# Two waits of one instruction change places: the scan of the state's difference

## The chip, the cores and the metric

One core of one Trainium2 chip runs the whole program. The metric is the device time of one execution in microseconds, the median of several runs; lower is better. The engines are TensorE (PE, matrix products), VectorE (DVE), ScalarE (ACT), GpSimd (POOL) and SyncE (SP); each has its own sequencer and instruction stream, and they meet at semaphores.

## What is computed

The reference takes 2500 nodes with 256 features and adds a graph network with three layers, a linear attention and, at the end, a recurrence over the nodes. Only the recurrence matters here:

```python
def step(carry, xs):
    h, c = carry
    xi_t, xf_t, xg_t, xo_t = xs
    i_t = sigmoid(xi_t + h @ V_i)
    f_t = sigmoid(xf_t + h @ V_f)      # not used in the result
    g_t = tanh(xg_t + h @ V_c)
    o_t = sigmoid(xo_t + h @ V_o)
    c_new = h * c + i_t * g_t
    h_new = o_t * tanh(c_new)
    return ((h_new, c_new), h_new)
```

The states h and c have 256 values, and the 2500 steps depend on each other.

## The kernel before

The program has 1519 lines and is written engine by engine: each engine has its own list of instructions, and every order between engines is a wait on a counting semaphore (`wait_ge`) against a value that grows by one with each step. What comes before the recurrence (up to some 718 us of the span) is not touched.

**The recurrence in chunks.** The 2500 positions are cut into 32 chunks (CH) of 80 steps (L), which run side by side: one step handles all 32 chunks, with the state held as 128 partitions x 64 columns (two halves of 256, 32 chunks each). A chunk doesn't know the state that it starts with, so the chunks are run in rounds: each round starts with the states that the neighbours ended with in the round before. Round 0 runs 72 steps, which are called not full (`full` is false). Then come full rounds of 80 steps each; in this execution there are three, 240 full steps. A full round gives TensorE the change of h only: TensorE adds up the product of V with the old h (`preload_old`, L1425), which it can do ahead of time, and the product of V with the difference new h minus old h (`add`, L1439), which it can do only when the new h is there.

**One full step, engine by engine.**

- TensorE waits for `new_done`, makes twelve small products with the difference (L1439: c's gate first, then the input's, then the output's), copies the next step's gates from SBUF into PSUM by a product with the identity (L1416), waits for `h_kept`, and adds the products of V with the old h (L1425, 24 of them); the last one raises `preloaded`.
- ScalarE makes the tanh of c's gate (L601), the sigmoid of the input gate (L603, raises `gi_done`), the sigmoid of the output gate (L606) and, once the new c is there, the tanh of c with its sign turned (L608, raises `tc_done`).
- VectorE multiplies h and c (L1074, raises `hc_done`), and makes the new c by a scan over pairs, which is a product and an addition in one instruction (L1078, raises `c_done`). It puts the old h with its sign turned beside it (L1086, raises `old_set`). A second scan (L1089) makes the difference of new and old h from the output gate, the tanh of c and the old h, and raises `new_done`. Then it writes the new h in float32 (L1095, raises `h_f32`), waits for `preloaded`, and writes it once more in the row that the next round reads (L1098, raises `h_kept`).

In a not-full step there is no old h: the product L1094 stands in the place of L1086 and L1089 and waits for `tc_done` alone.

**What sets the order.** VectorE's instructions are issued in the order of the program. The steps are unrolled by eight (UN), and a round is a loop over ten such blocks, so VectorE has a branch at every eighth step. The scan L1078 waits for `gi_done` (L1076, ScalarE's) and then for `hc_done` (L1077, VectorE's own). The scan L1089 waits for `old_set` (L1087, VectorE's own) and then for `tc_done` (L1088, ScalarE's).

Of the kernel before, what the change touches and what calls it, by code (L numbers as in the profile page):

```python
# [14 lines left out]
def graph_layer_kernel(nc, x, src, dst, W0, b0, W1, b1, W2, b2, Wf, bf, Wqkv, Wout, gamma,  # L15
# [68 lines left out]
    with ctx:  # L84
# [3 lines left out]
        def sem(name):  # L88
            return ctx.enter_context(nc.semaphore(name))
# [145 lines left out]
        def chunks(ap, o, shift=0):  # L235

            return ap.rearrange("p (k c) o -> p k c o", k=KH)[:, :, 1 - shift:CH + 1 - shift, o]
# [25 lines left out]
        S = {n: sem(n) for n in names}  # L263
# [366 lines left out]
        def _(dve):  # L630
# [327 lines left out]
            def hot_rows(p):  # L958

                c0, w = CHUNKS[p % NC]  # L960

                def body(t, rows, first, last):
                    n = p * ET + t
                    dve.wait_ge(S["gen_edges", p // NC], (t + (p % NC * ET + 1)) * 32)
                    nc.vector.tensor_scalar(gen_col[0:rows, :], gen_dst[0:rows, :], -float(c0), None, ALU.add) \
                        .then_inc(S["gen_cols"], 1)
                    dve.wait_ge(S["gen_cols"], n + 1)
                    nc.vector.tensor_scalar(gen_hot[0:rows, 0:w], gen_iota[0:rows, 0:w], gen_col[0:rows, 0:1],
                                            None, ALU.is_equal).then_inc(S["gen_hots"], 1)

                edge_tiles(dve, body)
# [73 lines left out]
            def gate_rests(m, first, b):  # L1045

                dve.wait_ge(S["g_stored"], m + 1)
                nc.vector.scalar_tensor_tensor(out=gate_columns(first, b, 1), in0=gate_sums(b),  # L1048
                                               scalar=gcol[:, b // KH, b % KH:b % KH + 1],
                                               in1=gate_columns(first, b, 0), op0=ALU.add, op1=ALU.subtract) \  # L1050
                    .then_inc(S["g_rest"], 1)
# [12 lines left out]
            def kc(ap):  # L1064
                return ap.rearrange("p (k c) -> p k c", k=KH)

            def body(r, j, u, full, gates_of=None):
                n = r * L + j * UN - SKIP
                now, new = u % 2, (u + 1) % 2
                h_in = before[:, :, :, ds(j * UN + u, 1)].rearrange("p k c t -> p k (c t)")  # L1070
                h_out = behind[:, :, :, ds(j * UN + u, 1)].rearrange("p k c t -> p k (c t)")
                kept = rows_h[:, :, ds(j * UN + (u + 1), 1), 1:].rearrange("p k t c -> p k (t c)")
                dve.wait_ge(S["h_f32"], n + (u + 1))
                nc.vector.scalar_tensor_tensor(out=kc(terms[:, :, 1]), in0=h_in, scalar=-1.0, in1=kc(cell[:, now]),  # L1074
                                               op0=ALU.mult, op1=ALU.mult).then_inc(S["hc_done"], 1)
                dve.wait_ge(S["gi_done"], n + (u + 1))  # L1076
                dve.wait_ge(S["hc_done"], n + (u + 1))  # L1077
                nc.vector.tensor_tensor_scan(pairs[:, new].rearrange("p n o -> p (n o)"),  # L1078
                                             factors.rearrange("p n o -> p (n o)"),
                                             terms.rearrange("p n o -> p (n o)"),  # L1080
                                             0.0, ALU.mult, ALU.add).then_inc(S["c_done"], 1)
                if gates_of is not None and 1 <= u <= GB:
                    gate_rests(j * GB + (u - 1), gates_of, u - 1)
                if full:
                    m = (r - 1) * L + j * UN
                    nc.vector.tensor_scalar(old_h, kept, -1.0, None, ALU.mult).then_inc(S["old_set"], 1)  # L1086
                    dve.wait_ge(S["old_set"], m + (u + 1))  # L1087
                    dve.wait_ge(S["tc_done"], n + (u + 1))  # L1088
                    nc.vector.tensor_tensor_scan(news[:, new], factors_h.rearrange("p n o -> p (n o)"),  # L1089
                                                 terms_h.rearrange("p n o -> p (n o)"),  # L1090
                                                 0.0, ALU.mult, ALU.add).then_inc(S["new_done"], 1)
                else:
                    dve.wait_ge(S["tc_done"], n + (u + 1))
                    nc.vector.tensor_tensor(chunks(new_h[new], 1), go, tc, ALU.mult).then_inc(S["new_done"], 1)  # L1094
                nc.vector.tensor_tensor(h_out, go, tc, ALU.mult).then_inc(S["h_f32"], 1)  # L1095
                if full:
                    dve.wait_ge(S["preloaded"], m + (u + 1))
                nc.vector.tensor_tensor(kept, go, tc, ALU.mult).then_inc(S["h_kept"], 1)  # L1098

            def steps(r, first, end, full):  # L1100
                lo, hi = first // UN, end // UN
                if not full:
                    with dve.Fori(lo, hi - 1) as j:
                        for u in range(UN):
                            body(r, j, u, False, j * UN + UN)
                    for u in range(UN):
                        body(r, hi - 1, u, False, 0)
                    return
                with dve.Fori(lo, hi) as j:
                    for u in range(UN):  # L1110
                        body(r, j, u, True)
# [408 lines left out]
```

## Time and profile before

| | us |
|---|---|
| median of three runs | 1374.91 |
| lowest, highest | 1371.24, 1375.74 |
| the profiled execution's own time | 1375.86 |
| its span, first to last instruction | 1374.2 |
| TensorE matmul busy in the span | 1190.9 (87%) |
| VectorE busy | 826.6 (60%) |
| ScalarE busy | 412.2 (30%) |
| mean granted TensorE clock | 0.76 of full |

Busy time of TensorE counts pipelined products whose ends are modelled, so 87% is not an engine at its limit. The chain is the sequence of work that ended last, followed back from the last instruction; what isn't on it costs nothing as long as it stays off it.
### The profile page before, as it was taken

To read this page: it belongs to the slowest core of one execution; us is meant where nothing else is said; L and a number is where in the kernel's file an instruction comes from. 1 tells how busy PE (TensorE), PEld (TensorE's weight loads), DVE (VectorE), ACT (ScalarE), POOL (GpSimd) and SP (SyncE) were. 2 spreads that over 40 slices of the span, in tenths; PEclk is the share of its full clock that TensorE was granted. 3 is DMA by queue.
4 is the path that set the end of the run, shared out by engine and by line. 5 is a ranking of instruction groups with operands and counts; after the bars stand their busy time and mean duration, and the time that the engine had idled before them with its cause. 6 is when DMAs were issued, how large, how long until landed. Compare 5 with 4: busy or idle time off the path is not lost.

```text
span 1374.2 us, 40416 instructions
## 1 busy us (share of the span) xinstructions
PE 1190.9 (87%) x14495; PEld 814.5 (59%) x14495; DVE 826.6 (60%) x2694; ACT 412.2 (30%) x1673; POOL 25.8 (2%) x47
## 2 busy tenths in 40 slices
PE   4878896689999999999988888799978999789985
PEld 2446644554444444444556666688877888678874
DVE  5557789975332323221567666766666777677775
ACT  2223425720011001100035444333333333333331
POOL 1013000000000000000000000000000000000000
PEclk9988996579999999999989988655555555555555
DMA  6000000000000000000010000000000000000002
GB/s 198 1 1 1 1 0 16 1 1 1 0 8 8 0 0 0 0 0 0 0 47 1 0 0 1 3 0 0 0 1 2 0 0 0 3 1 0 0 0 77
DMA packets 14755, 12.97 MB, mean 9 GB/s; under 512 B 2168, under 2 KB 14428, under 8 KB 14684
## 3 DMA queue, kind: packets, MB, share of 16 engines
q1 hardware_dynamic: 14684, 11.99, 2.9%
q8 instruction: 48, 0.79, 0.2%
q14 instruction: 23, 0.19, 0.0%
HBM read 9.43 MB, written 2.56 MB: 9 GB/s over the span
## 4 chain that ended last, share of the span: by engine, by line
PE 48%; DVE 31%; ACT 13%; issue 7%; DVEq 1%; DMA 0%; ACTq 0%
PE bank L1352 19%; PE bank L1167 9%; DVE Yp L1078 8%; DVE Yp L1089 7%; PE bank L1439 6%; DVE rz L927 5%; ACT Yp L608 5%; ACT Yp L603 4%; PE bank L1398 4%; PE bank L1372 4%; ACT Yp L601 3%; PE bank L1252 1%; PE bank L1416 1%; DVE AT L1048 1%; PE bank L1198 1%
## 5 line engine op out<-in xcount | busy, mean ns | idle before, releaser
L1352 PE MATMUL bank<-AT,Yp 128*128 (+2 forms) x1200 | 258.0, 376 | 2.4 <-DVE Yp L886 2.4
L1439 PE MATMUL bank<-Yp,rz 128*128 128x32 f16 x3744 | 155.0, 187 | 83.8 <-DVE Yp L1089 63.4
L1425 PE MATMUL bank<-Yp,rz 128*128 (+1 forms) x2880 | 204.5, 191 | 0.0
L1352 PEld LDWEIGHTS bank<-AT,Yp 128*128 (+1 forms) x1200 | 117.4, 98 | 144.3 <-issue 10.5
L1439 PEld LDWEIGHTS bank<-Yp,rz 128*128 128x128 f16 x3744 | 125.4, 103 | 127.6 <-DVE Yp L1089 89.0
L1416 PE MATMUL bank<-AT,ident_h 128*128 (+1 forms) x1878 | 200.0, 225 | 1.1 <-DVE AT L1048 1.1
L1425 PE MATMUL bank<-Yp,Wd 128*128 (+1 forms) x2880 | 199.7, 188 | 0.0
L1078 DVE TENSOR_TENSOR_SCAN Yp<-Yp 128x128 f32<-128x128 f32 x312 | 132.4, 425 | 106.4 <-ACT Yp L603 102.8
L1425 PEld LDWEIGHTS bank<-Yp,rz 128*128 128x128 f16 x2880 | 178.1, 104 | 7.4 <-issue 0.2
L1425 PEld LDWEIGHTS bank<-Yp,Wd 128*128 128x128 f16 x2880 | 181.4, 106 | 0.0
L1416 PEld LDWEIGHTS bank<-AT,ident_h 128*128 128x128 f16 x1878 | 147.6, 106 | 19.1 <-DVE AT L1048 1.5
L1089 DVE TENSOR_TENSOR_SCAN Yp<-Yp 128x132 f16<-128x132 f32 x240 | 103.8, 433 | 74.3 <-ACT Yp L608 74.3
L601 ACT ACTIVATE Yp<-bank 128x64 f32<-128x64 f32 x312 | 71.1, 228 | 231.9 <-PE bank L1439 231.5
L1006 DVE SCALAR_TENSOR_TENSOR tmp<-bank,scale,rz 128x512 f32<-128x512 f32 (+1 forms) x30 | 20.9, 737 | 188.2 <-PE bank L1352 188.2
L1167 PE MATMUL bank<-Wcat,hT 128*128 128x512 f32 (+1 forms) x320 | 124.9, 546 | 3.9 <-DVE X L894 3.9
L608 ACT ACTIVATE Yp<-Yp 128x64 f32<-128x64 f32 x312 | 82.1, 263 | 121.5 <-DVE Yp L1078 121.5
L573 ACT ACTIVATE hT<-tmp 128x512 f32<-128x512 f32 (+1 forms) x30 | 18.7, 624 | 301.1 <-DVE tmp L1017 300.7
L1167 PEld LDWEIGHTS bank<-Wcat,hT 128*128 128x128 f32 x320 | 56.8, 189 | 71.2 <-issue 38.5
L1074 DVE SCALAR_TENSOR_TENSOR Yp<-AT,Yp 128x64 f32<-128x64 f32 x312 | 82.2, 263 | 8.4 <-issue 5.5
L1398 PE MATMUL bank<-hT,Wcat 128*128 (+1 forms) x240 | 79.2, 462 | 1.6 <-DVE AT L1048 0.9
L1095 DVE TENSOR_TENSOR AT<-Yp 128x64 f32 (+1 forms) x312 | 77.4, 248 | 0.0
L606 ACT ACTIVATE Yp<-bank 128x64 f32<-128x64 f32 x312 | 73.3, 235 | 0.0
(195 smaller groups left out, 1296.6 us busy)
## 6 DMA issues: line engine op xcount, KB each, us to landing
out<-X SPq DMA_DIRECT2D x4, 512.0 KB
X<-in_x SPq DMA_DIRECT2D x3, 640.0 KB, 6.0
Wcat<-in_L_gnn_Wf SPq DMA_DIRECT2D x4, 256.0 KB, 4.2
AT<-in_L_mix_Wqkv SPq DMA_DIRECT2D x1, 768.0 KB, 8.5
Wcat<-in_L_gnn_W SPq DMA_DIRECT2D x3, 256.0 KB, 5.1
Wd<-in_L_gnn_W SPq DMA_DIRECT2D x3, 256.0 KB, 5.7
AT<-in_src SPq DMA_DIRECT2D x1, 640.0 KB
AT<-in_dst SPq DMA_DIRECT2D x1, 640.0 KB
```

The lines of the kernel that those rows point to most:

```text
L601: nc.scalar.activation(factors[:, :, 1], ps[2 + u % 2][:, 0:GW], ACT.Tanh)
L608: nc.scalar.activation(tc, cell[:, (u + 1) % 2].rearrange("p (k c) -> p k c", k=KH), ACT.Tanh, scale=-1.0).then_inc(S["tc_done"], 1)
L1074: nc.vector.scalar_tensor_tensor(out=kc(terms[:, :, 1]), in0=h_in, scalar=-1.0, in1=kc(cell[:, now]), op0=ALU.mult, op1=ALU.mult).then_inc ...
L1078: nc.vector.tensor_tensor_scan(pairs[:, new].rearrange("p n o -> p (n o)"), factors.rearrange("p n o -> p (n o)"), terms.rearrange("p n o ...
L1089: nc.vector.tensor_tensor_scan(news[:, new], factors_h.rearrange("p n o -> p (n o)"), terms_h.rearrange("p n o -> p (n o)"), 0.0, ALU.mult ...
L1095: nc.vector.tensor_tensor(h_out, go, tc, ALU.mult).then_inc(S["h_f32"], 1)
L1167: ins = nc.tensor.matmul(bank[:, off:off + w.shape[2]], hT[:, k, col(t)], w[:, k, :], start=(k == 0), stop=(k == KH - 1))
L1352: ins = nc.tensor.matmul(ps[base + k][:, 0:w], lhs, rhs, start=start and part == 0, stop=stop and part == 1)
L1398: ins = nc.tensor.matmul(ps[6 + b % 2][:, 0:CH * UN].rearrange("p (c t) -> p c t", t=UN), Ucat[:, k, col(b)], hT[:, k, :].rearrange("p (c ...
L1416: nc.tensor.matmul(ps[2 * g + u % 2][:, 0:GW], ident_h[:, :], part, start=q == 0, stop=False, skip_group_check=True)
L1425: ins = nc.tensor.matmul(bank[:, o:o + CH], w[:, k, col(b)], rows_h[:, k, ds(row, 1), first:first + CH] .rearrange("p t c -> p (t c)"), st ...
L1439: ins = nc.tensor.matmul(bank[:, o:o + CH], Vhi[:, k, col(b)], chunks(new_h[u % 2], 1, shift)[:, k], start=False, stop=k == KH - 1, skip_g ...
```

## The change

The two waits in front of the scan L1089 change places. The semaphores, the values waited for and the number of instructions in the source stay as they are; so does every other line. In the not-full step nothing changes.

```diff
                 if full:
                     m = (r - 1) * L + j * UN
                     nc.vector.tensor_scalar(old_h, kept, -1.0, None, ALU.mult).then_inc(S["old_set"], 1)
+                    dve.wait_ge(S["tc_done"], n + (u + 1))
                     dve.wait_ge(S["old_set"], m + (u + 1))
-                    dve.wait_ge(S["tc_done"], n + (u + 1))
                     nc.vector.tensor_tensor_scan(news[:, new], factors_h.rearrange("p n o -> p (n o)"),
                                                  terms_h.rearrange("p n o -> p (n o)"),
                                                  0.0, ALU.mult, ALU.add).then_inc(S["new_done"], 1)
```

## Rows read from the trace of the kernel before

**Rows 1.** The page: the chain's shares by engine, and the second scan's group.

```profile
PE 48%; DVE 31%; ACT 13%; issue 7%; DVEq 1%; DMA 0%; ACTq 0%
...
L1089 DVE TENSOR_TENSOR_SCAN Yp<-Yp 128x132 f16<-128x132 f32 x240 | 103.8, 433 | 74.3 <-ACT Yp L608 74.3
```

**Rows 2.** Chain of waits, full steps, in time order: start us, us, what.

```profile
1101.81 0.27 ACT Yp L608
1102.08 0.03 issue
1102.11 0.02 DVEq L1088
1102.13 0.04 issue
1102.17 0.44 DVE Yp L1089
...
1102.66 0.31 PE bank L1439 x4
...
1102.99 0.13 ACT Yp L601
1103.12 0.22 ACT Yp L603
1103.34 0.02 issue
1103.37 0.44 DVE Yp L1078
...
1104.19 0.45 DVE Yp L1089
```

**Rows 3.** Single lines: xcount, ns min/median/max, first and last start.

```profile
L1077 DVEq EVENT_SEMAPHORE  x312: 21/21/21, 717.8 to 1350.3; - x156
...
L1088 DVEq EVENT_SEMAPHORE  x240: 21/21/21, 866.7 to 1351.3; - x120
...
L1086 DVE TENSOR_SCALAR Yp<-Yp x240: 169/172/178, 866.2 to 1350.9; 128x64 f32 x120
...
L603 ACT ACTIVATE Yp<-bank x312: 221/223/233, 718.0 to 1350.3; 128x64 f32<-128x64 f32 x156
...
L608 ACT ACTIVATE Yp<-Yp x312: 259/263/271, 718.7 to 1351.0; 128x64 f32<-128x64 f32 x156
```

**Rows 4.** Chain of waits, not-full step, at the tanh.

```profile
781.02 0.27 ACT Yp L608
781.29 0.02 issue
781.31 0.25 DVE Yp L1094
```

**Rows 5.** VectorE's timeline, full step: start us, us, line, operation.

```profile
1101.69 0.17 DVE L1086 TENSOR_SCALAR Yp<-Yp 128x64 f32 x1
...
1102.64 0.22 DVE L1098 TENSOR_TENSOR Yp<-Yp 128x64 f32 x1
```

**Rows 6.** VectorE's timeline at a loop's end.

```profile
913.23 0.43 DVE L1089 TENSOR_TENSOR_SCAN Yp<-Yp 128x132 f16<-128x132 f32 x1 [0.32 <-ACT Yp L608]
...
914.55 0.42 DVE L1078 TENSOR_TENSOR_SCAN Yp<-Yp 128x128 f32<-128x128 f32 x1
```

**Rows 7.** Table of waits, full steps: us in total, times, longest.

```profile
DVE Yp L1074 <- issue: 3.5, 17, 0.3
```

**Rows 8.** TensorE's timeline around the new products' start.

```profile
1102.30 0.19 PE L1425 MATMUL bank<-Yp,Wd 128*128 x1
1102.66 0.51 PE L1439 MATMUL bank<-Yp,rz 128*128 128x32 f16 x12 [0.17 <-DVE Yp L1089]
```

**Rows 9.** Full steps as one stretch: busy by engine, then PEclk.

```profile
core 0: us, PE busy (x) PEld busy (x) DVE busy (x) ACT busy (x) POOL busy (x), PEclk, DMA share, GB/s
866.70:1352.00 485.30, 421.42 (x10038) 376.05 (x10038) 338.89 (x1444) 173.20 (x956) 0.00 (x0) 0.50 0.00 1
```

## The prediction

> **What bounds the kernel now.** I read the page first: the chain that ended last is 48% TensorE, 31% VectorE, 13% ScalarE and 7% "issue", with a small entry of its own for VectorE's sequencer, DVEq [rows 1]. No engine is simply full; the time is a relay. So I opened the chain of waits inside the stage that the diff touches, the full steps of the scan [rows 2]. One step there goes: TensorE's first four products with the new difference (0.31 us), ScalarE's two functions (0.13 and 0.22), VectorE's first scan L1078 (0.44), ScalarE's tanh of c, L608 (0.27), VectorE's second scan L1089 (0.44), and round again. The second scan starts at 1102.17 and the next one at 1104.19, so a step takes 2.02 us, and it has no spare time on this path: each piece starts where the one before it lands. The edited line lies on it.
>
> The reader is to look at the joints. From L603 to the scan L1078 the joint is one "issue" piece: 1103.34 to 1103.37, 0.03 us. From L608 to the scan L1089 it is three: issue 0.03, DVEq L1088 0.02, issue 0.04, together 1102.08 to 1102.17, some 0.09 to 0.10 us [rows 2]. An instruction of VectorE's sequencer stands between the tanh and the scan.
>
> Which wait is it? Both scans have two waits. For each, one sequencer instruction is recorded, EVENT_SEMAPHORE, on the line of the wait that is written second: L1088 240 times, L1077 312 times [rows 3]. I read from its times what it waits for. The last one of L1088 starts at 1351.3. The last old copy (L1086) starts at 1350.9 and takes 0.17, so it is over at 1351.07; the last tanh starts at 1351.0 and takes 0.26, so it is over at 1351.26. The instruction went off with the tanh: it waits for tc_done. The last one of L1077 starts at 1350.3, while L603, the source of that scan's first wait, starts at 1350.3 and takes 0.22, and so was not over: this one waits for hc_done, the second wait. So, twice: **the wait written first travels with the scan, and the one written second becomes a sequencer instruction in front of it.** In L1077's case the late signal is the first and costs 0.03 us; in L1088's the late signal is the second and costs 0.10. A third witness is the not-full step. Its product L1094 has tc_done as its only wait, from the same tanh: L608 over at 781.29, L1094 at 781.31, 0.02 to 0.03 us [rows 4].
>
> **The change, part by part.** Nothing is added or removed; the two waits trade places.
>
> *The tanh's wait.* It now travels with the scan, the position that costs 0.03 instead of 0.10: 0.07 us less from the end of L608 to the start of L1089. The full steps are 240, one L1089 each [rows 1], three rounds of 80. 240 x 0.07 = 16.8 us. The bounds of this term: the chain's two-decimal pieces allow 0.06 to 0.07, so 14.4 to 16.8; nothing in the rows gives more than the whole joint, 0.10, or 24. I take 0.07, since L1094 is released by the very same signal, and the timeline's starts and durations (L608 1101.81 + 0.26 = 1102.07, scan 1102.17) read 0.10 as the present joint.
>
> *The old copy's wait.* It becomes the sequencer instruction. The copy starts at 1101.69 and takes 0.17 [rows 5], so it is over at 1101.86. Through the same three-piece joint (0.10) the scan is ready to be released at 1101.96. The tanh ends at 1102.07. Cost nothing, hidden by the tanh, with 0.11 us to spare. If that cover were gone, the scan would start 0.10 behind the copy.
>
> *What is queued behind it.* On VectorE these are the products L1095 and L1098, the step's h x c (L1074), and at every eighth step the loop's branch. They now pass the sequencer while the scan still waits. In an ordinary step that buys nothing: the two products follow the scan by fixed distances. At a loop's end it does. There the scan started at 913.23 and the next L1078 at 914.55, 1.32 us later [rows 6]; in the ordinary step the same distance is 1102.17 to 1103.37, 1.20 [rows 2]. The difference is issue: the sequencer takes the branch only after it was let go by the tanh, and L1074 is late. The waits put 3.5 us over 17 times on that [rows 7], idle of the engine, of which only what lies beyond 1.20 us counts on the path. With nine inner loop ends in the first round at about 0.12, that is 9 x 0.12 = 1.1 us; in later rounds the steps show next to none. The sequencer now lets the scan go at 1101.96 instead of 1102.17, 0.21 earlier in the step, while the scan itself starts only 0.07 earlier: the branch gains 0.14 on the scan, more than the 0.12 it is late by. I take 1.0 of it; bounds 0 and 1.1.
>
> *What is late next.* Three neighbours could take the gain. TensorE: its last old product starts at 1102.30 and the new ones at 1102.66 [rows 8], an idle 0.17 us even when the pipelined ends are counted; 0.07 fits, and TensorE's own work in a step starts from the scan too and moves with it. L1098's wait for `preloaded`: those products end at 1102.30 + 0.19 = 1102.49, L1098 starts at 1102.64 [rows 5, 8], 0.15 of room, 0.08 afterwards; if it were gone, L1098 would be late, but the chain doesn't pass through it. TensorE's clock is 0.50 of full in the whole stage, the lower of its two levels, 1.2 GHz [rows 9]; denser steps give it no further to fall.
>
> **Sum.** 16.8 + 1.0 = 17.8 us. The profiled execution took 1375.86 (span 1374.2 and 1.7 around it): 1375.86 - 17.8 = 1358.1. It lies 0.95 above the median of the runs, by which the sum would be 1357.1. I forecast 1357.5. What no run can tell from no change is about 0.3%, 4 us.
>
> **A rule weighed.** The joint of L1088 is three times that of a travelling wait [rows 2, 4]. The Trainium skill's Perfetto Trace Analysis (Per-engine timelines) says that VectorE's instructions wait in a queue of their own while the sequencer reads on, and that a sequencer-only instruction holds the sequencer until its semaphores are there; by that rule, the joint falls to the travelling one's 0.03. Against this change speaks the Trainium skill's VectorE: DVE Perf Modes (The DRAIN you can't avoid): chained copies took the same time with a semaphore after each as with one at the end, so a wait costs nothing extra. By that rule the sum would be 0 and the time that of the second case below.
>
> **Rivals.**
> *No change, 1371 to 1376 us.* A satisfied wait has to be handled somewhere, and the cost may come from there being two, whichever is late: the joint would be 0.10 in both orders. For it: every L1089 has the same two waits before and after. Against it: L1078 has two waits as well and a joint of 0.03 [rows 2]. That the change doesn't do what it says, the waits being assigned by something other than their order, ends at the same time. 5 in 100.
>
> *Half the gain, 1362 to 1369.* TensorE takes part of it back: a step of 2.02 would come down only to where TensorE's work fills it, at 1.97 to 2.00. The modelled ends leave 0.17, so it would need records that are 0.1 us too early, in every step. 4 in 100.
>
> *Slower, about 1383.* Both waits become sequencer instructions, since the two waits' kinds (another engine's, VectorE's own) no longer fit the scan: one more piece of 0.02 and part of an issue piece, 0.03 to 0.04 each step, 240 x 0.035 = 8.4 us more. It decides as soon as L1087 and L1088 both show 240 such instructions. Against it: L1078 carries another engine's semaphore already, with VectorE's own in front, the very pair in the new order [rows 3]. 2 in 100.
>
> **Chances.** The forecast has 89 in 100. Its range: a gain of 14.4 + 0 gives 1361.5 and one of 16.8 + 1.1 gives 1358.0, each 0.95 less by the median; the whole joint's 24 us would need a scan that starts as the tanh ends, which no row shows; the runs of before spread from 1371.2 to 1375.7, 3.7 below the median and 0.8 above it, which moves each end. 1353.5 to 1362. Faster by over 0.3%: 89 + 4, so 93. Within: 5. Slower: 2.
>
> **What would show it.** After: L1088 still records 240 sequencer instructions, now going off at the copy's end, before the tanh's; no DVEq L1088 in the chain; idle ahead of L1089 down from 74.3 us, 0.31 each [rows 1], to about 58, 0.24 each; starts of L1089 1.95 apart; at the first round's loop ends L1089 to L1078 1.20 instead of 1.32. Wrong would be: a joint still at 0.10 (the order doesn't matter), or a joint of 0.03 with steps longer than 1.95, the excess then standing as idle of L601 or as a later L1439, which names TensorE.

## The result, and the profile after

The changed kernel takes 1368.83 us (median of 22 runs, 1361.71 to 1373.25) against 1372.47 for the kernel before (22 runs). The ratio is 0.9972, 95% interval 0.9961 to 0.9983: 3.8 us less, between 2.3 and 5.4. The forecast was 1357.5, with 1353.5 to 1362 as its range. The kernel got faster, but by about a fifth of what was forecast. The time is off by 11.3 us; the gain is off by more, 3.8 in place of 17.8, since the 22 runs of the kernel before have a median 2.4 us below that of the three runs that the forecast started from.

The page of the changed kernel, its span and the group of the second scan (the group's idle time was 74.3 us [rows 1], and 58 was expected):

```profile
span 1370.1 us, 40256 instructions
...
L1089 DVE TENSOR_TENSOR_SCAN Yp<-Yp 128x132 f16<-128x132 f32 x240 | 103.7, 432 | 71.3 <-ACT Yp L608 71.2
```

The span fell from 1374.2 to 1370.1 us and the instructions from 40416 to 40256, 160 fewer, although the diff removes none. Those 160 point to the cause. Single lines of the changed kernel (xcount, ns min/median/max, first and last start in us):

```profile
L1088 DVEq ALU_OP  x160: 40/40/40, 1022.7 to 1347.2; - x160
L1088 DVEq EVENT_SEMAPHORE  x80: 21/21/21, 864.5 to 1019.7; - x80
```

Against [rows 3], which has 240 semaphore instructions on L1088, the reader sees two kinds of steps. The first 80, round 1, have the semaphore instruction. The 160 of rounds 2 and 3 have none; in its place stands a register addition of 40 ns. The kernel before had the same additions, one line higher (its trace, the line L1087):

```profile
L1087 DVEq ALU_OP  x160: 40/40/40, 1028.9 to 1350.7; - x160
```

They compute m + (u + 1), the value that `old_set` is waited for. In round 1 m is j * UN, and j * UN + (u + 1) is a row number that the step needs anyway; no addition is recorded for it. In the later rounds m has a round's offset and the sum has to be made. Before, it was made ahead of both waits, beside other work. After, the tanh's wait is written first, the addition follows, and the old copy's wait comes behind it. The chains of waits of the changed kernel show what each kind costs. Round 1:

```profile
907.42 0.27 ACT Yp L608
907.70 0.02 issue
907.72 0.44 DVE Yp L1089
```

Round 2:

```profile
1103.61 0.27 ACT Yp L608
1103.88 0.03 issue
1103.91 0.04 DVEq L1088
1103.95 0.04 issue
1103.99 0.44 DVE Yp L1089
```

In round 1 the joint is one piece, 0.02 to 0.03 us, as forecast. In round 2 it has three pieces again, and the middle one has grown from 0.02 [rows 2] to 0.04: 0.11 to 0.12 in all. The medians over a round, from the end of L608 to the start of L1089, are 0.101 us before the change, 0.033 in round 1 of the changed kernel and 0.120 in its rounds 2 and 3. The addition is the first instruction behind `wait tc_done`, so it is the addition that waits for the tanh, and the scan is left with `old_set`.

The distances between the starts of all L1089 in both traces, added up by kind of step (us). A loop end is a step with a branch of VectorE in it, an inner step is any other within a round:

| | before | after | change |
|---|---|---|---|
| round 1, 70 inner steps | 140.99 | 136.17 | -4.8 |
| round 1, 9 loop ends | 19.11 | 19.10 | 0.0 |
| round 2, 70 inner steps | 141.08 | 142.15 | +1.1 |
| round 2, 9 loop ends | 18.21 | 18.31 | +0.1 |
| round 3, 70 inner steps | 141.03 | 142.24 | +1.2 |
| round 3, 9 loop ends | 18.25 | 18.98 | +0.7 |
| between the rounds, 2 | 5.98 | 5.64 | -0.3 |
| first to last L1089 | 484.64 | 482.59 | -2.0 |

An inner step of round 1 takes 1.945 us in place of 2.015, those of rounds 2 and 3 take 2.03.

### The profile page after: what moved, and what is told of

Its sections match the earlier page's. It is cut to its first block, busy times and chain, and to the rows that moved or that the text cites. A ratio compares the mean times of both kernels' runs of the same rounds, so it can differ in the third digit from the quotient of the medians.

```text
span 1370.1 us, 40256 instructions
## 1 busy us (share of the span) xinstructions
PE 1188.6 (87%) x14495; PEld 813.7 (59%) x14495; DVE 828.0 (60%) x2694; ACT 411.7 (30%) x1673; POOL 25.5 (2%) x47
## 4 chain that ended last, share of the span: by engine, by line
PE 48%; DVE 31%; ACT 13%; issue 7%; DVEq 1%; DMA 0%; ACTq 0%
PE bank L1352 19%; PE bank L1167 9%; DVE Yp L1078 8%; DVE Yp L1089 7%; PE bank L1439 6%; DVE rz L927 5%; ACT Yp L608 5%; ACT Yp L603 4%; PE bank L1398 4%; PE bank L1372 4%; ACT Yp L601 3%; PE bank L1252 1%; PE bank L1416 1%; DVE AT L1048 1%; DVE AT L818 1%
## 5 line engine op out<-in xcount | busy, mean ns | idle before, releaser
L1078 DVE TENSOR_TENSOR_SCAN Yp<-Yp 128x128 f32<-128x128 f32 x312 | 132.4, 424 | 106.1 <-ACT Yp L603 102.4
L1089 DVE TENSOR_TENSOR_SCAN Yp<-Yp 128x132 f16<-128x132 f32 x240 | 103.7, 432 | 71.3 <-ACT Yp L608 71.2
L608 ACT ACTIVATE Yp<-Yp 128x64 f32<-128x64 f32 x312 | 81.9, 262 | 122.1 <-DVE Yp L1078 122.1
L1074 DVE SCALAR_TENSOR_TENSOR Yp<-AT,Yp 128x64 f32<-128x64 f32 x312 | 82.3, 264 | 9.2 <-issue 6.9
L1095 DVE TENSOR_TENSOR AT<-Yp 128x64 f32 (+1 forms) x312 | 77.5, 248 | 0.0
```

The costliest lines, as they stand in the source:

```text
L608: nc.scalar.activation(tc, cell[:, (u + 1) % 2].rearrange("p (k c) -> p k c", k=KH), ACT.Tanh, scale=-1.0).then_inc(S["tc_done"], 1)
```

## The experiments

**The addition taken away.** The counts of `old_set` and `preloaded` start L - SKIP = 72 higher, which makes m + (u + 1) the n + (u + 1) that the step already uses. `e1_one_count` has the new order, `e2_one_count_old_order` the old one.

```diff
-            dve.sem_inc(S["h_kept"], 1)
+            dve.sem_inc(S["h_kept"], 1); dve.sem_inc(S['old_set'], L - SKIP); dve.sem_inc(S['preloaded'], L - SKIP)
...
                     dve.wait_ge(S["tc_done"], n + (u + 1))
-                    dve.wait_ge(S["old_set"], m + (u + 1))
+                    dve.wait_ge(S["old_set"], n + (u + 1))
...
-                    dve.wait_ge(S["preloaded"], m + (u + 1))
+                    dve.wait_ge(S["preloaded"], n + (u + 1))
```

> The new order of waits, but the counts of old_set and preloaded start 72 higher, so that both waits use the value n + (u + 1) that the other waits of the step have in a register already; no addition is left at L1088. Theory A (in rounds 2 and 3 the value m + (u + 1) needs a register addition of its own, which stands between the two waits, takes the tanh's wait and holds the sequencer): all 240 joints from L608 to L1089 are 0.03 us, steps 1.945 apart in all three rounds, 240 x 0.07 = 16.6 us less than before, of which the loop ends may keep about 2: 1356 to 1359 us, ratio to before 0.988 to 0.990. Rival B (something else about the later rounds, whatever the register holds): round 1 stays at 0.03 and rounds 2 and 3 at 0.12, time as after the change, 1367 to 1370.

Measured: 1359.54 us, ratio to before 0.989 (0.9869 to 0.9911), half a us above the expected range. The single lines L1088 and L1089 of this kernel, and what its second scan sat idle for:

```profile
L1088 DVEq EVENT_SEMAPHORE  x240: 21/21/21, 865.6 to 1337.5; - x120
...
L1089 DVE TENSOR_TENSOR_SCAN Yp<-Yp x240: 431/433/435, 865.8 to 1337.7; 128x132 f16<-128x132 f32 x120
...
  ACT Yp L608: 57.8, 240
```

57.8 us of idle in 240 steps is 0.24 each, the number forecast. First to last L1089 is 471.9 us, 12.7 less than before, and the inner steps take 1.947, 1.946 and 1.947 us in the three rounds: 14.3 us less over 210 of them. The 27 loop ends gave none of it; their sum rose from 55.6 to 57.3 us. Rival B falls.

> The same higher counts with the old order, old_set first and tc_done second. Theory A: the joint is 0.10 in all 240 steps, L1088 records 240 semaphore instructions, and the time is that of before within 0.2% (1371 to 1375), since the addition was never on the path there. If the counts themselves were worth time (a rival cause for whatever e1 gains), this run is faster than before by the same amount as e1.

Measured: 1373.98 us, ratio 1.0006 (0.9987 to 1.0026); idle ahead of L1089 74.0 us, first to last L1089 486.1. The counts by themselves are worth nothing; with them in place, the order is worth all of it.

**The addition put where there was none.** `e3_register_in_all` starts both counts 5 higher and waits for m + (u + 6), so that round 1 has no register ready either.

```diff
-            dve.sem_inc(S["h_kept"], 1)
+            dve.sem_inc(S["h_kept"], 1); dve.sem_inc(S['old_set'], 5); dve.sem_inc(S['preloaded'], 5)
...
-                    dve.wait_ge(S["old_set"], m + (u + 1))
+                    dve.wait_ge(S["old_set"], m + (u + 6))
...
-                    dve.wait_ge(S["preloaded"], m + (u + 1))
+                    dve.wait_ge(S["preloaded"], m + (u + 6))
```

> The new order, with both counts started 5 higher and waited for at m + (u + 6), a value that no other instruction of the step has in a register, so that round 1 needs the addition as well. Theory A: the addition at L1088 is recorded 240 times, the joint is 0.12 in all 240 steps, steps are 2.03 apart in round 1 too; against before 240 x 0.02 = 4.6 us more, 1376 to 1379, ratio 1.002 to 1.005. Rival B: round 1 keeps its 0.03 and the time is that of after the change, 1367 to 1370.

Measured: 1375.96 us, ratio 1.0022 (1.0005 to 1.0039): the same reordering, now slower than before. Single lines, and a step of round 1 in the chain of waits:

```profile
L1088 DVEq ALU_OP  x240: 40/40/40, 857.4 to 1347.8; - x120
...
  ACT Yp L608: 78.7, 240
```

```profile
899.87 0.27 ACT Yp L608
900.14 0.03 issue
900.16 0.04 DVEq L1088
900.20 0.04 issue
900.25 0.44 DVE Yp L1089
```

Round 1's joint is now the three-piece one, 0.12, and its inner steps take 2.034 us.

**The addition moved.** `e4_hoist` has the kernel after the change, its values and its order; a wait that is always met makes the sum ahead of the old copy.

```diff
-                    m = (r - 1) * L + j * UN
+                    m = (r - 1) * L + j * UN; dve.wait_ge(S['h_kept'], m + (u + 1))
```

> The new order and the old counts; a wait that is always met, h_kept against m + (u + 1), stands ahead of the old copy, so that the same addition is made before the old copy and not between the two waits. The value waited for is unchanged, only the place of the addition moves. Theory A: the joint is 0.03 in all 240 steps, time as e1 within 2 us (1356 to 1360). Rival (the cost is that of waiting against a fresh register, not that of the place): rounds 2 and 3 stay at 0.10 to 0.12 and the time at 1367 to 1370.

Measured: 1354.66 us, ratio 0.9873 (0.9839 to 0.9906). L1088 again has 240 semaphore instructions, idle ahead of L1089 is 57.7 us, first to last L1089 470.9. A step of round 2 in its chain:

```profile
1100.83 0.27 ACT Yp L608
1101.10 0.02 issue
1101.12 0.44 DVE Yp L1089
```

Same addition, same register, one instruction more per step, and the whole gain: it is the place that costs, not the register. It fell below the expected 1356 to 1360 by little more than a us; the ranges of its runs and of e1's overlap.

**One wait alone.** `e6_one_wait`, on top of e1, moves the old copy and its wait ahead of the first scan.

```diff
+                if full:
+                    nc.vector.tensor_scalar(old_h, kept, -1.0, None, ALU.mult).then_inc(S["old_set"], 1)
                 dve.wait_ge(S["gi_done"], n + (u + 1))
                 dve.wait_ge(S["hc_done"], n + (u + 1))
+                if full:
+                    dve.wait_ge(S["old_set"], n + (u + 1))
...
-                    nc.vector.tensor_scalar(old_h, kept, -1.0, None, ALU.mult).then_inc(S["old_set"], 1)
                     dve.wait_ge(S["tc_done"], n + (u + 1))
-                    dve.wait_ge(S["old_set"], n + (u + 1))
```

> e1_one_count with the old copy L1086 and its wait moved ahead of the first scan (L1078), so that the second scan waits for tc_done alone. Theory A (a wait that is met early and stands in front costs nothing on the path): the joint is 0.03 us as in e1, inner steps 1.945 apart, time that of e1 within 0.3%, at loop ends up to 0.15 us more each since the copy now stands between the late L1074 and L1078. Rival (a second wait costs a few hundredths of a us even where it is met early): the joint is shorter than in e1 and the time lower.

Measured: 1363.81 us, ratio 0.9927 (0.9908 to 0.9946). In this kernel the second scan is L1091:

```profile
1101.25 0.27 ACT Yp L608
1101.52 0.02 issue
1101.55 0.45 DVE Yp L1091
```

The joint is as in e1, so a second wait that is met early and stands in front of the scan costs nothing on the path. First to last L1091 is 474.0 us, 2.1 more than in e1. The inner steps are the same, 1.946; the loop ends sum to 59.6 us against 57.3, which is where the copy now stands behind the late L1074. So the place of the copy costs, not the number of waits. The medians' difference, 4.3 us, is more than the 0.3% that was expected.

**The loop ends.** The forecast had 1.0 us of gain there, and the table shows none. A loop end of the changed kernel in round 1, from the chain of waits:

```profile
909.37 0.27 ACT Yp L608
909.65 0.02 issue
909.67 0.07 DVE Yp L1089
909.74 0.28 issue
910.02 0.10 DVE AT L1095
910.12 0.01 issue
910.14 0.07 DVE Yp L1098
910.21 0.24 issue
910.45 0.06 DVEq L1109
910.51 0.06 issue
910.57 0.06 DVEq L1074
910.63 0.05 issue
910.67 0.28 DVE Yp L1074
...
911.04 0.43 DVE Yp L1078
```

From L1089 to L1078 it takes 1.37 us, where it took 1.32 [rows 6] and 1.20 was forecast. The chain leaves the scan and runs over VectorE's sequencer (L1109 is the loop; the branch itself is not among these pieces). By the sequencer's records, the branch starts 0.50 us behind the scan's start; before it was 0.43. So it didn't come earlier with the freed sequencer, and measured from the tanh it didn't move at all: 0.10 + 0.43 and 0.03 + 0.50. My thought was that it waits for `preloaded`, TensorE's products with the old h, since L1098's wait stands between the scan and the branch. `e7_high_half`, on top of e1, leaves out half of these products, at the price of a less exact result.

```diff
-                        for w in (Vhi, Vlo):
+                        for w in (Vhi,):
```

> e1_one_count without the low halves of the weights in TensorE's products with the old h (12 of 24 products of each full step are left out, so the result is less exact), which lets preloaded come some 0.3 us earlier in each step. Theory A for the loop ends (VectorE's sequencer stands at L1098 until preloaded is met, and only then takes the branch, so that the branch is tied to TensorE's old products and not to the tanh): the branch starts 0.26 to 0.30 us after the scan at every loop end in place of 0.50, the loop-end steps fall to 1.95 to 2.03, inner steps stay at 1.945; 3 to 4 us less than e1. Rival (the branch is tied to the scan or the tanh): it stays at 0.50 and the loop-end steps at 2.03 to 2.24.

Measured: 1352.62 us, two runs, ratio 0.9852 (0.9817 to 0.9888); first to last L1089 467.4 against e1's 471.9. VectorE's timeline at the same loop end, e1 having 1.40 us from L1089 to L1078 (910.81 to 912.21):

```profile
902.60 0.43 DVE L1089 TENSOR_TENSOR_SCAN Yp<-Yp 128x132 f16<-128x132 f32 x1 [0.24 <-ACT Yp L608]
902.95 0.24 DVE L1095 TENSOR_TENSOR AT<-Yp 128x64 f32 x1
903.06 0.22 DVE L1098 TENSOR_TENSOR Yp<-Yp 128x64 f32 x1
903.36 0.26 DVE L1074 SCALAR_TENSOR_TENSOR Yp<-AT,Yp 128x64 f32<-128x64 f32 x1
903.78 0.42 DVE L1078 TENSOR_TENSOR_SCAN Yp<-Yp 128x128 f32<-128x128 f32 x1 [0.16 <-ACT Yp L603]
```

1.18 us, an ordinary step, with 0.16 us of waiting for L603 in it. The branch starts 0.25 behind the scan in all inner loop ends but one, and the loop-end steps take 1.94 to 2.00 us, one of them 2.09. The stretch fell by 4.5 us where 3 to 4 were expected; the medians differ by 6.9, but this one is of two runs. L1098 itself starts 0.46 to 0.47 behind the scan with and without the low halves, so a view of VectorE's instructions alone shows no wait for `preloaded`; it is the sequencer that stood there.

`e5_half_loop_ends` unrolls VectorE's loop by 16, and `e9_no_loop` writes all 80 steps out, both on top of e1.

```diff
-                with dve.Fori(lo, hi) as j:
-                    for u in range(UN):
-                        body(r, j, u, True)
+                with dve.Fori(lo // 2, hi // 2) as j:
+                    for u in range(2 * UN):
+                        body(r, j * 2, u, True)
```

> e1_one_count with VectorE's loop over the full steps unrolled by 16 in place of 8, so that 15 loop ends are left of 30; the other engines keep their loops. Theory A (what e1 and the changed kernel lack to the forecast lies at VectorE's loop ends, where a step takes 2.03 to 2.24 us against 1.945): the steps that lose their branch fall to 1.945, 12 to 15 of them by 0.08 to 0.29, 2 to 3 us in all: 1356 to 1358 against e1's 1359.5, more or less by what fetching the longer code costs. Rival (the excess belongs to TensorE's or ScalarE's loop ends at the same step): those steps stay at 2.03 to 2.24 and nothing is gained.

Measured: 1355.67 us, ratio 0.9866 (0.9846 to 0.9887), first to last L1089 469.2 us, 2.7 less than e1. The steps that lost their branch take 1.940 to 1.950; those that kept it take 2.11 to 2.20, more than in e1's second round (2.03), so that not all of e1's excess there was won.

```diff
-                with dve.Fori(lo, hi) as j:
+                for j in range(lo, hi):
                     for u in range(UN):
                         body(r, j, u, True)
```

> e1_one_count with all 80 steps of every full round written out on VectorE, so that no loop end and hardly a register instruction is left inside a round. Theory A (the 27 inner loop ends keep what is missing to 0.07 us a step): all steps of a round are 1.945 apart, first to last L1089 falls from 471.9 us to about 467, and the time to 1350 to 1356. Rival (the code is 21 times as long and runs once, so that fetching it costs more than the branches did): some steps show idle ahead of L1074 or L1078 put down to issue, and the stretch stays at 470 us or above.

Measured: 1354.57 us, ratio 0.9865 (0.9838 to 0.9892), first to last L1089 467.2 us. In rounds 2 and 3 no step inside a round is longer than 1.96. In round 1 five are, by 0.2 us, 16 steps apart, which is 128 recorded instructions of VectorE and its sequencer, and with no branch on VectorE near. The chain of waits at the second of them:

```profile
911.34 0.27 ACT Yp L608
911.61 0.24 issue
911.86 0.45 DVE Yp L1089
```

The tanh is over and the scan starts 0.25 us later, in all five 0.25 to 0.27, where every other step of the round has 0.03. That is the sign that the rival named for the fetching of longer code, idle put down to issue, though at L1089 and not at L1074 or L1078. It cost some 1.1 us in round 1, and rounds 2 and 3, written out as well, show none of it. That it is the fetching is not shown.

**Where the code lies.** From the branch to the first instruction of the loop it takes either 0.12 to 0.14 or 0.22 to 0.24 us in the programs with a loop of eight steps, alike for nearly all loop ends of one round, but not for the same rounds in each program; the two profiles of the changed kernel agree in it (0.24, 0.13 to 0.14 and 0.22). `e8_pad8`, on top of e1, moves the loops by eight instructions.

```diff
-            rounds(dve, steps, after)
+            [dve.sem_inc(S["warm_done"], 1) for _ in range(8)]; rounds(dve, steps, after)
```

> e1_one_count with eight more semaphore instructions on VectorE ahead of all rounds; they run once and cost some 0.2 us off the path, but they move the code of all the loops by eight instructions. If the time from the branch to the first instruction of the loop hangs on where the code lies: in e1 it is 0.24, 0.14, 0.22 us in rounds 1, 2 and 3; here round 2 has its loop where e4_hoist had a slow one and becomes 0.22, and round 3 where the kernel before had a fast one and becomes 0.14. Rival (it hangs on the round, on what it waits for or on chance): 0.24, 0.14, 0.22 again. Inner steps stay at 1.945; the whole time as e1 within 2 us.

Measured: 1354.69 us, two runs, ratio 0.9867 (0.9834 to 0.9901), first to last L1089 469.7. The rounds have 0.24, 0.12 and 0.14: round 3 fell by 0.08 as expected, round 2 did not rise. In e1's round 3 a second piece of 0.11 us lay between L1074 and L1078, and it went too, so that the nine loop ends fell from 2.21 to 2.03 us on average. The place of the code matters, but my rule for which place is slow was wrong. The stretch is 2.2 us shorter than e1's and the median of the two runs 4.9 lower, where at most 2 were expected. The place of the code also accounts for round 3 of the changed kernel: its loop ends take 2.11 instead of 2.03 with a branch of 0.22 instead of 0.14.

**The changed kernel again.**

> The changed kernel once more, unchanged, for a second profile. If the 2.0 us by which the stretch from the first to the last L1089 shrank (484.6 to 482.6) is a property of the program, it is 482.6 within 0.5 again, with joints of 0.03 in round 1 and 0.12 in rounds 2 and 3, and only what lies ahead of it moves (the first L1089 started between 857 and 867 us in the profiles so far). If that stretch itself wanders by some us, the account by joints doesn't hold. Time 1366 to 1371.

Measured: 1368.83 us, ratio 0.9971 (0.9952 to 0.999). The scan's line in this second profile:

```profile
L1089 DVE TENSOR_TENSOR_SCAN Yp<-Yp x240: 431/433/435, 857.3 to 1340.3; 128x132 f16<-128x132 f32 x120
...
  ACT Yp L608: 71.5, 239
```

First to last is 482.9 us, against 482.6 in the first profile, so the account by steps is a property of the program. The start of the stretch is not: 857.3 here and 864.7 there, the same kernel. The span of a single profile tells little of a change in this part; the stretch does.

## Why the prediction was wrong, point by point

**What bounds the kernel: right.** The relay of [rows 2] is unbroken in the inner steps, and 0.07 us off a joint is 0.07 off the step: 2.015 became 1.945 in round 1, and 1.946 to 1.947 in all three rounds of e1. At loop ends the chain leaves it, as shown above.

**Which wait travels: right for what was read, and short by one case.** "The wait written first travels with the scan" holds when nothing but the scan follows. The step that failed is the one before the sum: "Nothing is added or removed; the two waits trade places." Between the two waits stands an addition in 160 of 240 steps, and the wait written first goes to the addition, not to the scan. I had those additions, 160 on L1087, in the trace, and did not ask what the count of 160 out of 240 meant.

**The tanh's wait: 16.8 us forecast.** It came to -4.8 in round 1 (70 x 0.07) and +2.3 in rounds 2 and 3 (140 x 0.016, the joint being 0.12 in place of 0.10). With the addition out of the way, e1 has 14.3 us less in its inner steps, 210 x 0.068. The price of a step was right; the count was not, even for the kernel that I took it for: the 27 loop ends, which the 240 included, gave nothing.

**The old copy's wait costs nothing: right.** In e1, e4 and round 1 the joint is 0.03 with the copy's wait in front.

**What is queued behind: wrong.** "They now pass the sequencer while the scan still waits." The semaphore instruction for the old copy does go early; what comes behind the scan doesn't. In e1, the last semaphore instruction of L1088 starts at 1337.5, the last scan at 1337.7; the single line L1095 has its register instruction there:

```profile
L1095 DVEq FUSED_REGOPS  x304: 57/57/65, 719.4 to 1337.7; - x152
```

It goes off with the scan, not 0.2 us ahead of it with the semaphore instruction; the records have it 0.015 behind the scan's start in the changed kernel's round 1. A register instruction does not overtake a scan that waits. The Trainium skill's Perfetto Trace Analysis (Per-engine timelines) has the sequencer ready to decode the next instruction once it has pushed one into the wait queue; for the register instruction that follows a waiting one, the trace here does not agree. The same holds at L1098, and there it decided the loop ends: the 1.0 us that I counted, and the 0.07 for each of 27 loop ends within the 16.8, did not come. TensorE's products with the old h end 2.33 us behind the start of the preceding step's scan, in both kernels alike (medians of round 1), and so come later against a scan that has moved up: 0.31 us behind its start before, 0.38 after. I had called that neighbour harmless because the chain didn't pass through L1098. In ordinary steps that is so; at a loop end it passes through the sequencer that stands at L1098. In "the branch gains 0.14 on the scan" the 0.21 is the part that failed: the branch stayed where it was, the scan moved up by 0.07, and the branch lost 0.07 on it.

**The rivals.** "No change" named the right outcome nearly, 1371 to 1376 against 1368.8, with the wrong mechanism: e1 against e2, the same two waits in either order, and e6, with one, refute the idea that waits cost by their number. "Half the gain", 1362 to 1369, has the measured time just inside its range, and that is luck: it had TensorE fill a step at 1.97 to 2.00 us, and e1's inner steps went down to 1.946 with all of TensorE's work in them. "Slower" had a grain of truth: a costlier sequencer instruction in the joint. e3 is that case in full, +0.22% where I had priced +0.6%. The rule of the Trainium skill's VectorE: DVE Perf Modes (The DRAIN you can't avoid), that a semaphore costs nothing extra behind chained copies, does not hold here for a wait that is met last: 0.03, 0.10 or 0.12 us, by what carries it.

**What stays open.** The stretch accounts for 2.0 us of the measured 3.8 (2.3 to 5.4). The rest lies ahead of the first L1089, since behind the last it is 22.8 us in both profiles; the start wanders by 9 us between profiles, and nothing shows that the change moves it. What makes a loop's branch take 0.13 or 0.23 us, why e6 lost 4.3 us to e1 in the medians but 2.1 in the stretch, and what held five scans of e9 for 0.2 us, was not settled.

## What to carry to other kernels

When an instruction has several waits, the one that is met last should be the one that the instruction itself carries, and that needs two things: the right order, and nothing in between, a register addition for the other wait's value least of all. Let waits of a step share one counter value, so that there is nothing to compute (0.989 instead of 0.997 here). Before pricing an edit per step, check that every count on the lines it touches is the number of steps; 160 of 240 means that the steps are of two kinds.

## What the runs showed that I had not expected

- A register instruction on VectorE does not pass an instruction that still waits, so a loop's branch is tied to the last wait ahead of it, even where the waiting instruction itself is not late (e7: the branch 0.25 instead of 0.50 us behind the scan).
- The same loop's branch takes 0.12 to 0.14 or 0.22 to 0.24 us by the program that surrounds it, which moved nine loop ends of round 3 by 0.08 us each between the kernel before and the changed one; between e1 and e8 they moved by 0.18, of which 0.08 is the branch.
- The best versions lie 1.3% below the kernel before, not 0.3%: e4 at 1354.7 us and e9 at 1354.6, against 1368.8 for the change as made.
